# Graph attention layer on one core: both halves of a step's weighted sum directly behind the spread of the next scores

### What is the reference?

```python
h = relu(layernorm(x))
q, k, v = h @ wq + bq, h @ wk + bk, h @ wv + bv
scores  = sum(q[dst] * k[src], -1) / 16 + edge_weight * we + be
exp_s   = exp(scores - segment_max(scores, dst)[dst])
attn    = exp_s / max(segment_sum(exp_s, dst)[dst], 1e-12)
out     = segment_sum(v[src] * attn[:, None], dst)
y = layer_norm(h + out + h @ ws + bs) * g1 + b1
z = layer_norm(y + gelu(y @ w_ff1 + b_ff1) @ w_ff2 + b_ff2) * g2 + b2
return x + z
```

### What does the change do?

The first half of the weighted sum (groups 0 and 1, which closes the accumulation and raises `summed`) is moved from behind the expansion of q to directly behind the other half. Nothing else changes.

```diff
                         spread_scores(1 - k)
                         pe.wait_ge(probs_done, s + 1)
                         sum_rows(1 - k, 1, slot)
+                        sum_rows(1 - k, 0, slot)
                         pe.wait_ge(exp_done, s + 1)
                         turn_probs(k)
                         pe.wait_ge(onehot_done, s + (S + 4))
                         pe.wait_ge(dotted[0], s + 3)
                         expand_q(1 - k, 0, b)
                         pe.wait_ge(dotted[1], s + 3)
                         expand_q(1 - k, 1, b)
-                        sum_rows(1 - k, 0, slot)
                         slot = slot_of(pe, step_of[u])
```

### Where does the old version spend its time?

The page is one execution under the profiler, slowest core; times in us unless marked ns, Lnnn a source line. Parts: engine busy times, 40 slices in busy tenths (PEclk is TensorE's granted clock), DMA queues, the critical chain, the costliest instruction groups (busy, mean ns, idle before and its releaser), DMA issues. The chain is left out here.

```text
span 3066.4 us, 66636 instructions
## 1 busy us (share of the span) xinstructions
PE 2427.7 (79%) x15042; PEld 2001.6 (65%) x15043; DVE 1746.1 (57%) x7385; ACT 1154.1 (38%) x2601; POOL 1632.6 (53%) x1828
## 2 busy tenths in 40 slices
PE   7577778777887777777778788878777787879998
PEld 5465666666666666666666666666666666768897
DVE  7455555555555555555455555555555555557787
ACT  6333333333333333333333333333333333335666
POOL 5355565556555555555555555655555555551254
PEclk9789988989899889989898998989998899899999
DMA  7233333333333333333333333333333333333122
GB/s 236 69 105 106 107 109 107 107 103 111 103 109 105 104 95 107 101 99 104 92 101 99 101 96 97 110 99 93 103 98 99 93 98 103 89 99 101 53 83 65
DMA packets 148147, 311.29 MB, mean 102 GB/s; under 512 B 33566, under 2 KB 84625, under 8 KB 148104
## 3 DMA queue, kind: packets, MB, share of 16 engines
q0 software_dynamic: 75264, 205.62, 23.1%
q1 hardware_dynamic: 54718, 90.19, 9.1%
q10 hardware_dynamic: 18122, 14.96, 1.6%
HBM read 290.21 MB, written 20.43 MB: 101 GB/s over the span
## 5 line engine op out<-in xcount | busy, mean ns | idle before, releaser
L504 POOL DMA_INDIRECT work<-h_rows,idx x1536 | 1455.0, 947 | 1202.2 <-SPq L388 809.2
L1081 PE MATMUL bank<-work 128*128 x3528 | 1002.9, 410 | 157.9 <-ACT work L645 110.8
L1046 PE MATMUL bank<-q,onehot 128*128 x5316 | 748.6, 293 | 136.8 <-DVE norms L855 131.4
L1081 PEld LDWEIGHTS bank<-work 128*128 128x128 f32 x3528 | 652.7, 206 | 245.5 <-issue 177.4
L1046 PEld LDWEIGHTS bank<-q,onehot 128*128 128x128 bf16 x5316 | 550.5, 105 | 264.2 <-issue 124.9
L645 ACT COPY work<-bank 128x512 f32<-128x512 f32 x440 | 258.3, 587 | 1058.5 <-remote 615.1
L855 DVE SCALAR_TENSOR_TENSOR norms<-bank,work 128x257 bf16<-128x257 f32 x1326 | 503.2, 424 | 187.6 <-remote 142.5
L1052 PE MATMUL bank<-ident,mean 128*128 128x128 f32 x1764 | 290.9, 289 | 267.3 <-DVE mean L912 216.9
L855 DVE SCALAR_TENSOR_TENSOR work<-bank,work 128x257 bf16<-128x257 f32 x442 | 188.1, 426 | 488.4 <-remote 393.3
L1052 PEld LDWEIGHTS bank<-ident,mean 128*128 128x128 f32 x1764 | 207.1, 143 | 352.5 <-DVE mean L912 221.8
L912 DVE CUSTOM_DVE_ANT_0 work<-bank,work,mean 128x512 f32<-128x512 f32 x440 | 328.7, 747 | 104.6 <-issue 51.4
(11 more groups left out here) (200 smaller groups left out, 1789.0 us busy)
## 6 DMA issues: line engine op xcount, KB each, us to landing
dst_words<-dst_short SPq DMA_DIRECT2D x99, 512.0 KB
work<-h_rows,idx POOLq DMA_INDIRECT x1568
bias<-h_rows ACTq DMA_DIRECT2D x56, 128.0 KB
r_rows<-bias ACTq DMA_DIRECT2D x55, 128.0 KB
work<-r_rows SPq DMA_DIRECT2D x49, 128.0 KB, 2.6
h_rows<-acc SPq DMA_DIRECT2D x12, 512.0 KB, 7.0
work<-in_x SPq DMA_DIRECT2D x12, 512.0 KB, 4.0
out<-work SPq DMA_DIRECT2D x48, 128.0 KB, 1.8
```

The source lines that it names most:

```text
L504: pool.indirect_dma_start(rows[:, u, j, 0:D], None, h_rows, bass.IndirectOffsetOnAxis(idx[:, half, u * J + j:u * J + j + 1], 0)).then_inc( ...
L1046: last = nc.tensor.matmul(banks[j][:, 0:D1], onehot[:, k, j, :], q3[:, bass.ds(b, 1), c, 0:D1], start=(c == 0), stop=(c == 2))
L1081: last = nc.tensor.matmul(banks[6 + k][:, 0:D1], probs[k][:, j, :], rows[:, bass.ds(slot, 1), j, :], start=(j == 2), stop=(j == 1))
```

### What were the times without the change?

| | before |
|---|---|
| median of 3 runs | 3062.39 us (3057.61 to 3074.64) |
| profiled execution, its own time | 3068.14 us |
| its span in the trace | 3066.4 us |
| mean granted TensorE clock | 0.906 of full speed |
| TensorE matmul busy | 2427.7 us (79%) |
| VectorE busy | 1746.1 us (57%) |
| GpSimd busy | 1632.6 us (53%) |
| ScalarE busy | 1154.1 us (38%) |

### What was predicted before the run?

Bound alternates in the edge loop: TensorE nearly full in quiet steps, VectorE's wait for gathered rows in stalls. Gains of 60 and 30 us less a 30 us loss made it 60 us faster: 3003 us, range 2935 to 3062.

### Faster or slower?

New time over old: 1.0163, so slower.

The change made the kernel slower: 3124.23 us (3107.19 to 3139.55, 10 runs) against 3075.46 us (3057.61 to 3090.51, 10 runs of the kernel before beside it), a ratio of 1.0163 with a 95% interval of 1.0126 to 1.0199. The profiled execution took 3122.87 us, its span 3121.1 us, and the mean granted TensorE clock fell from 0.906 to 0.890.

A forecast was written before the change was run, and what follows sets the result against it.

The forecast's parts named there:

- the 5 us stalls: Edge loop: VectorE waits ahead of L855 for gathered rows, TensorE then ahead of the expansion (L1046), 131 us in 78 waits.
- The gain in the stalls, 60 us: Stalled steps: sum done before the wait, spread starts about 1.5 us sooner; one stall in each of some 55 trips.
- Another 30 us from the earlier release: Shorter stalls: 30 us gained; slots released 1.8 us earlier in a quiet step, by the stall in a stalled one.
- The queue's 684 us of waiting for sums: The queue that hands out slots waited 684 us for the sums; cited beside the earlier release of slots.
- The loss in quiet steps, 30 us: Quiet steps: expansion ends 0.87 us later, VectorE's products lose slack; about 0.15 us more in 200 steps costs 30 us.
- the strongest way to the other side: Late expansion makes VectorE's chain set every quiet step, 0.4 us more in each of 250: 3090 us; slower given 0.12.

### Why was the prediction wrong?

The kernel was forecast 60 us faster and became 49 us, 1.6%, slower. Two parts of the loss were measured. The order alone, with the expansion last in the step, costs 15 us: with all gathers behind the first eight chunks left out, the changed kernel took 2270.3 us and the kernel before 2255.0. The earlier release of the slots costs 18 us more: TensorE's signals are held while GpSimd issues a run of gathers, and the release moves those runs to another place in the step. With the new order kept but the slots given back 1.4 us later, the kernel took 3137.3 us against 3154.9 us for the change on the same chip. The kernel before took 3113.8 us there; of the 41 us between, some 8 belong to neither part, if the 15 us hold beside the gathers too.

**What a stall is.** The prediction read the 5 us stalls as VectorE waiting for gathered rows. This step failed first. The trace of the kernel before already spoke against it: in the stall at 1467 us ScalarE's copies out of PSUM, which need no gathered row, started 4 to 6 us behind the matmuls that they read, within 0.2 us of VectorE. No recorded wait of VectorE ahead of its multiplication ended with the word that a chunk had landed. What all of them waited for were TensorE's signals, which arrived in a row from 1466.52 to 1466.87, behind a run of gathers that had ended at 1464.86. With the gathers left out every such signal came 0.014 us (median) behind its matmul, and of 571 us of TensorE's idle time in the loop 27 were left. The Trainium skill, Perfetto Trace Analysis, section "Tensor Engine Instruction (MATMUL, LD_WEIGHTS)", says that a matmul's reported end is an estimate and that its semaphore is pushed only once PSUM has acknowledged the bytes; the trace agrees: the signal came up to 8.2 us behind the reported end here.

**The gain in the stalls, 60 us.** It is not shown. Behind runs of eight gathers TensorE sat idle for 434 us instead of 497, but there were also fewer of these runs, 91 instead of 100: 4.8 us a run instead of 5.0. In a second trace of the changed kernel, on a slower chip, it was 476 us in 94 runs, 5.1 each; with the new order and the slots given back late, where the half of the sum stands ahead of the wait just as well, 521 us in 83 runs, 6.3 each. The half of the sum is done while the signals are held, as forecast, but the spread need not start sooner for it: in the changed kernel's stall at 1412 us it waits another 0.96 us for VectorE's mask behind the expansion.

**Another 30 us from the earlier release.** This term had the wrong sign: the release costs 18 us. The queue's 684 us of waiting for sums were no loss to be won back, since in the kernel before no recorded wait ahead of the multiplication ended with the word of a landed chunk. After the change the queue waits for the sums even longer, 868 us in the same window. What the release does is to set the moment at which GpSimd starts. Of 179 runs of four gathers 104 began within the first 2.0 us behind the start of a spread; with the change 8 of 198 do, and 109 begin 3.0 to 5.5 us behind it, at the end of a step; with the slots given back late 131 of 215 are within the first 2.0 us again. The signals that such a run holds are then others. Delay of a signal behind the modelled end of its matmul, in the median of the semaphore records (up to 11% of them are missing), us:

| signal of | before | changed | changed, second trace | slots given back late | transposes between the halves | no gathers |
|---|---|---|---|---|---|---|
| spread | 1.10 | 0.17 | 0.49 | 0.20 | 0.19 | 0.014 |
| sum | 1.41 | 0.51 | 0.52 | 0.99 | 0.47 | 0.014 |
| transposes | 0.48 | 1.35 | 1.47 | 0.02 | 0.54 | 0.014 |
| expansion, first half | 0.21 | 0.58 | 0.02 | 0.89 | 0.88 | 0.014 |
| expansion, second half | 1.13 | 0.02 | 0.02 | 1.82 | 0.60 | 0.014 |

With the slots given back late the sum's signal is raised inside the expansion; in the column beside it the transposes stand between the two halves of the sum. The two traces of the changed kernel agree on the sum, the transposes and the second half; the other two rows scatter.

The change moves the delay from the second half of the expansion and from the sum to the transposes, and takes nearly half of the slack of the transposes' reader. A quiet step of the kernel before, then one of the changed kernel, from the timeline:

```profile
1426.21 0.60 PE L1075 MATMUL bank<-ident,work 128*128 128x128 f32 x4
...
1429.29 1.03 PE L1081 MATMUL bank<-work 128*128 x4
```

```profile
1454.80 0.60 PE L1075 MATMUL bank<-ident,work 128*128 128x128 f32 x4
...
1457.01 1.90 PE L1081 MATMUL bank<-work 128*128 x8
```

From the end of the transposes to the sum that needs their copy there were 2.48 us, now there are 1.61; the copy takes 0.59. A delay of 1.4 us fits into the first and not into the second. In the changed kernel's trace:

```profile
1401.00 0.95 POOL L504 DMA_INDIRECT work<-h_rows,idx  x1 [0.30 <-issue]
1402.25 0.95 POOL L504 DMA_INDIRECT work<-h_rows,idx  x1 [0.30 <-issue]
```

```profile
1402.10 0.60 PE L1075 MATMUL bank<-ident,work 128*128 128x128 f32 x4
...
1405.10 0.48 PE L1081 MATMUL bank<-work 128*128 x1 [0.62 <-ACT work L645]
```

```profile
1404.35 0.59 ACT L645 COPY work<-bank 128x512 f32<-128x512 f32 x1 [2.93 <-remote]
```

The transposes end at 1402.70, the last gather of the run at 1403.20, the copy starts at 1404.35, and TensorE stands idle for 0.62 us ahead of the sum. Waits for this copy behind runs of four gathers grew from 10 to 65 us, and TensorE's idle time behind these runs from 71 to 157 us (151 in the second trace). With the transposes put between the halves the kernel took 3135.9 us, 19 us less than the change beside it, though the times of the two overlap.

The trace shows a second way. The sync engine waits for the signal of a sum before it tells VectorE of the next landed chunk, so a late sum also delays that word: it ended 53 of VectorE's waits in the changed kernel (88.7 us), 3 with the slots given back late (1.3 us), none before. Over all waits the word came 17 us in total behind the expansion's own signal (10 in the second trace). What of that reaches TensorE is not shown: without the gathers it came 15 us behind in the changed order, and seven steps of eight took no longer for it.

The 18 us do not show as idle time. In the traces of the two kernels on one chip TensorE was idle for 629 us with the early release and 642 with the late one; what the late release gave back shows at the clock, where the half-clock cost is 204 us instead of 226.

**The loss in quiet steps, 30 us, and the strongest way to the other side.** The sign was right and the size twice too large: 15 us, measured without the gathers. The forecast laid it on 200 quiet steps (and, in its way to the slower side, on 250 of them at 0.4 us each; 100 us against a gain of 60 come to 3102 us and not to the 3090 that it names). Without the gathers seven steps of eight keep their period within 0.01 us, and only the first step of a trip grows, by 0.24 us. The kernel came out slower, as that way says, but not by that way.

**The clock was left out.** TensorE's half-clock cost, half of the time in which it worked while granted 1.2 of 2.4 GHz, grew from 211 to 237 us (226 in the second trace): the time at the lower level went from 519 to 618 us of the loop. About half of the 49 us that the loop grew by are this.

**What stays open.** By which way the release costs its 18 us was not separated: the transposes' signal, the word that a chunk has landed and the clock all move with it. The slots given back late and the transposes between the halves gave back 18 and 19 us, each alone, and were not tried together. Why the clock stayed higher with the late release, at more idle time, is not known. Why a run of gathers holds TensorE's signals and not those of VectorE and ScalarE, and whether it is GpSimd's issue or the packets that does it, was not tried.

### What carries over to other kernels?

When several engines resume within a few tenths of a microsecond of each other, compare each one's start with the end of what it reads: if the producer had been done for microseconds, the signal was late, and what is blamed for the wait (here the gathered rows) may have been there all along. Before an earlier release is counted as a gain, ask what the engine that it releases does to the others, and which signals it will meet at its new place in the step. Work that moves ahead of a wait also pushes back the signal of what it passes (here the transposes', by half of the sum); look at how much slack the reader of that signal has left.

### What did the runs show of the hardware?

Signals of TensorE to other engines were held while GpSimd issued indirect gathers back to back. In the kernel before, of the signals whose matmul ended between 2.5 us behind the start of a run and the end of its last gather, 904 of 983 came more than 0.5 us late; of 858 signals of VectorE and ScalarE in the same stretches none came more than 0.02 us late. The longest delay of a run was 7.0 us on average for runs of eight gathers (some 10 us long) and 2.4 us for runs of four, and the held signals came through 1.8 and 1.1 us (median) behind the end of the last gather. With the gathers left out the kernel before took 0.7217 of its time (0.7188 to 0.7246), though the transfers had kept the DMA engines only about a third busy.
